# Leaving out the products with a tile of zeros inside attention

### Which function is being tuned?

```python
def attn(x):                     # 16 heads of 8, 4 groups of keys and values
    x = x + global_latent_attn(rmsnorm(x, norm1_w), ...)   # causal softmax(q k / sqrt(8)) v
    x = x + local_gqa_attn(rmsnorm(x, norm2_w), ...)       # 0 <= i - j < 32
    return x

x = layernorm(hidden + attn(hidden))
x = layernorm(x + ffn(x))        # shared + sum of the chosen two experts' silu(x g) * (x u) d
```

### What does the change do?

The table of places is emptied, so `warm` issues neither products nor the wait for a side bank. Nothing else differs.

```diff
-WARM = {('turn_parts', 3, 2): (7, 0), ('weigh', 37): (6, 1), ('score', 138): (2, 0), ('score', 168): (4, 0), ('score', 177): (3, 0), ('score', 192): (3, 0), ('turn_tokens', 14): (3, 0), ('wo', 35): (3, 0), ('score', 248): (4, 0), ('choose_rank', 3): (9, 0), ('score', 265): (15, 0), ('score', 277): (3, 0), ('wo', 50): (3, 0), ('score', 308): (4, 0), ('wo', 57): (4, 0), ('weigh', 170): (4, 0), ('wo', 59): (7, 0), ('turn_tokens', 17): (10, 0), ('fill_gate', 4): (6, 0), ('turn_parts', 17, 2): (3, 0), ('score', 316): (3, 0), ('score', 4): (3, 0), ('turn_parts', 2, 2): (16, 0), ('weigh', 135): (1, 1), ('weigh', 150): (6, 0)}
+WARM = {}
```

### Where does the old version spend its time?

The page is one execution under the profiler, slowest core; times in us unless marked ns, Lnnn a source line. Parts: engine busy times, 40 slices in busy tenths (PEclk is TensorE's granted clock), DMA queues, the critical chain, the costliest instruction groups (busy, mean ns, idle before and its releaser), DMA issues. The chain is left out here.

```text
span 664.7 us, 17265 instructions
## 1 busy us (share of the span) xinstructions
PE 569.6 (86%) x6466; PEld 330.3 (50%) x6466; DVE 477.6 (72%) x1275; ACT 445.4 (67%) x633; POOL 377.1 (57%) x427
## 2 busy tenths in 40 slices
PE   2597899999999898888999989798968999999970
PEld 1132233243444234443333334346758999999860
DVE  3656678768997578978579799369764668644984
ACT  3476888878777887767887576562726875275553
POOL 2548555645545544544243677852687756777581
PEclk9999999899999999999999999799997999999995
DMA  8433402980000000000000011110223131255434
GB/s 233 195 132 131 132 1 65 313 281 5 2 7 4 1 18 5 18 5 19 17 2 6 7 38 38 42 36 2 36 65 111 45 103 46 71 133 161 138 104 126
DMA packets 56577, 48.08 MB, mean 72 GB/s; under 512 B 27392, under 2 KB 53664, under 8 KB 55840
## 3 DMA queue, kind: packets, MB, share of 16 engines
q1 hardware_dynamic: 45408, 35.64, 18.7%
q0 software_dynamic: 4352, 9.05, 4.1%
q10 hardware_dynamic: 6736, 2.30, 1.3%
HBM read 35.30 MB, written 28.98 MB: 97 GB/s over the span
## 5 line engine op out<-in xcount | busy, mean ns | idle before, releaser
L972 ACT ACTIVATE prob<-ps_s 128x1024 f32<-128x1024 f32 x320 | 308.5, 1025 | 86.9 <-PE ps_s L1343 62.8
L1391 PE MATMUL ps_v<-prob,va 128*32 128x512 f32 x1152 | 154.1, 614 | 5.7 <-POOL prob L860 5.7
L1343 PE MATMUL ps_s<-qs,ks 32*128 32x512 f16 x576 | 99.5, 391 | 24.3 <-ACT prob L972 17.1
L1343 PEld LDWEIGHTS ps_s<-qs,ks 32*128 32x128 f16 x576 | 24.5, 91 | 134.8 <-ACT prob L972 95.3
L1618 POOL DMA_INDIRECT y_rows<-y,to_row x72 | 70.7, 982 | 29.2 <-issue 17.3
L860 POOL TENSOR_SCALAR_AFFINE_SELECT prob<-prob 128x1024 f32<-128x1024 f32 x64 | 68.7, 1093 | 21.2 <-ACT prob L972 20.9
L1861 PE MATMUL ps_gu<-rows_t,expert_weights 128*128 128x128 f32 x576 | 72.3, 280 | 0.3 <-ACT expert_weights L1678 0.3
L1861 PEld LDWEIGHTS ps_gu<-rows_t,expert_weights 128*128 128x128 f32 x576 | 69.1, 196 | 0.5 <-issue 0.5
L1655 ACT ACTIVATE gated<-ps_gu 128x512 f32<-128x512 f32 x46 | 27.4, 596 | 50.5 <-PE ps_gu L1861 33.8
L1757 DVE TENSOR_TENSOR hidden_t<-ps_gu,gated 128x512 f32<-128x512 f32 x46 | 31.7, 689 | 37.9 <-ACT gated L1655 36.2
L1892 PE MATMUL ps_y<-weights,hidden_t 128*128 (+1 forms) x368 | 50.3, 280 | 5.2 <-DVE hidden_t L1757 5.1
(11 more groups left out here) (229 smaller groups left out, 1027.2 us busy)
## 6 DMA issues: line engine op xcount, KB each, us to landing
x_rows<-in_blank SPq DMA_DIRECT2D x8, 2112.0 KB, 13.5
rows<-x_rows SPq DMA_DIRECT2D x72, 66.0 KB
chosen_y<-y_rows SPq DMA_DIRECT2D x8, 512.0 KB, 5.0
weights<-in_weights SPq DMA_DIRECT2D x1, 3456.0 KB, 13.3
vd<-v_rows SPq DMA_DIRECT2D x128, 4.0 KB
out<-result ACTq DMA_DIRECT2D x8, 256.0 KB, 2.3
marked<-in_hidden SPq DMA_DIRECT2D x3, 512.0 KB, 5.5
r_in<-in_hidden SPq DMA_DIRECT2D x6, 256.0 KB, 2.9
```

The costliest lines, as they stand in the source:

```text
L972: act.activation(probs_at(n, 0, SLOT_COLS), scores_at(n, 0, SLOT_COLS), ACT.Exp, scale=HD ** -0.5 / GAIN ** 2).then_inc(exped, 1)
L1343: last = pe.matmul(scores_at(n, j * BANK, BANK).rearrange("p (r q) -> p r q", r=REP), ks[b % QUERY_BATCHES][rows, kt * P:(kt + 1) * P], qs ...
L1391: last = pe.matmul(bank[g * VW:(g + 1) * VW, :, :], va[b % VALUE_BATCHES][:, kt, g, :], probs_at(n + g // 2, g % 2 * BANK, BANK).rearrange ...
```

### What were the times without the change?

| | |
|---|---|
| time, median of 3 runs (lowest to highest) | 668.7 us (668.64 to 669.18) |
| profiled execution, its own time | 666.47 us |
| its span | 664.7 us |
| PE busy | 569.6 us, 86% |
| DVE, ACT, POOL busy | 72%, 67%, 57% |
| mean granted clock of PE | 0.971 |
| PE busy between 400 and 480 us | 71.3 of 80 us |
| PE busy between 496 and 664.7 us | 141.9 of 168.7 us |
| scores of global attention (L1343), PE | 576, 99.5 us, 391 ns each |
| weighings of global attention (L1391), PE | 1152, 154.1 us, 614 ns each |
| exponentials (L972), ACT | 320, 308.5 us, 1025 ns each |

### What did the forecast say?

The prediction took PE as attention's fullest engine, with short gaps mostly waiting for ACT's exponentials. A clock loss of 12 to 17 us against 5 to 8 us given back made about 8 us slower: 677 us, range 666 to 690.

### What happened to the run time?

Run time went up by 0.82%.

The kernel without the products takes 672.5 us in the median of nine executions (671.6 to 676.3). The kernel before takes 668.2 us over the nine executions that it is compared with. The ratio is 1.0082, with a 95% interval of 1.0055 to 1.0108: 5.5 us slower. The profiled execution took 672.59 us, its span is 670.8 us, its mean granted clock 0.950 against 0.971. That of the kernel before was a good one: over 32 executions of it the mean clock has a median of 0.966 (0.956 to 0.971), over the nine of the kernel after 0.953 (0.938 to 0.958). Executions over 1.5% above the fastest of the same kernel are left out of every ratio.

The account below looks back on a forecast made before the run.

Parts of the forecast that it names:

- The bursts hold the clock, and without them PE's clock falls: In attention, a 2 us window with PE busy only 1.1 us is followed by lower clock, costing 1.7 us of PE's work.
- Ten to fifteen more low stretches, 17 to 25 us of PE's work: Without the bursts, ten to fifteen more stretches of reduced PE clock, each worth 1.7 us, 17 to 25 us of work.
- Above all after 340 us, where 16 of the 25 bursts lie: The added low-clock stretches come at the start, where 19 products stand close together, and above all after 340 us.
- The gaps absorb about a third, 12 to 17 us of loss are left: PE's idle gaps take up about a third of the 17 to 25 us lost, leaving 12 to 17 us.
- give-back: Time on the path returned by removing the products, forecast at 5 to 8 us.
- The products themselves hold back 5 to 8 us: About half the bursts run straight into the next PE operation, perhaps holding back some 20 us, 5 to 8 on the path.
- The score behind the burst of 15 starts at the same moment without it: After the 3.4 us burst PE still waited 0.7 us for ACT, so removing it would not move the next score.
- the forecast 4.1 us: PE's idle time ahead of the score behind the burst of 15, once that burst is gone.
- 677 us, range 666 to 690: Predicted time of the whole kernel without the products; chance 0.78 of slower by over 0.2%, 0.16 of faster.
- The forecast 8 us: Net slowdown of the kernel: 12 to 17 us lost to the clock against 5 to 8 us given back.

### Why was the prediction right in its direction, and which terms were off?

The main cause is the granted clock of TensorE. Without the products of zeros PE is idle for 89 us of attention instead of 68, its clock falls from 2.4 to 1.2 GHz in eight stretches of attention (44.4 us) instead of three (13.7 us), and at the start it rises 9 us later. In the profiled pair that costs PE 19.7 of the 35.4 us that the products took, and attention ends 6.3 us later. Five findings carry this. Over nine executions without the products the mean clock was 0.938 to 0.958, over 32 with them 0.956 to 0.971. The products' waits, kept without the products, gave nothing back (678.6 us). With the three bursts of the start kept (and one more), the clock rose at 35.4 us, nearly as before, and where ACT's exponentials had started 1.5 us later than before they were 0.2 us late. With the 15 late bursts alone this lag was 2.7 us at 340 us and still 2.7 us at the end of attention, in an execution whose clock was 0.963. And among executions of that one program the time went from 667.9 us at a clock of 0.966 to 677.5 us at 0.953, with not one instruction changed. The last finding alone would not say which came first, a slow PE or a low clock. At 362 us of the kernel without products the order is plain: the clock fell at 361.6 us, and the exponentials' lag rose from 2.3 us to 5.2 us behind it. What the findings do not show is that a stop of a given length makes the clock fall: between 50 and 55 us PE stops for 0.53, 0.53 and 0.84 us in both kernels, and the clock fell at 54.4 us without the products and held with them. The Trainium skill, "TensorE: Matmul & The Clock Gate", part 1, says of the window in which activity is measured that it "doesn't reset when your kernel starts"; that agrees with the same stops having two outcomes and with one program drawing several clocks, though no run here shows the window itself.

Point by point:

- *The bursts hold the clock, and without them PE's clock falls.* Right, shown as above for the kernel as a whole. Of the eight low stretches five follow stops of 1.0 to 2.2 us where products had stood; two had their like before, and the one at 54.4 us came with stops that were there before. The same page, section "A second HAM failure mode: psum-queue depth-cycling", tells of a kernel whose clock swings because PE idles briefly and often. The trace agrees that short gaps can be enough: in the kernel before, the clock fell at 127.4 us after two of only 0.48 and 0.43 us. They need not be: the same two gaps left it at 1.00 in the kernel without the products.
- *Ten to fifteen more low stretches, 17 to 25 us of PE's work.* The count was wrong; the size was right for the profiled pair. It is five more and a late start; but several are long, up to 10.2 us. (44.4 - 13.7 + 9) / 2 = 19.9 us of PE's work, and PE's busy time gives 19.7. The profiled execution of the kernel before had a clock at the top of its range, though. By the median clocks, 0.966 and 0.953, the low clock grew by 17 us over the span, which with the 9 us at the start makes an estimated 13 us of PE's work.
- *Above all after 340 us, where 16 of the 25 bursts lie.* There are 15. In the profiled pair the exponentials were 3.0 us late by then, and 3.3 us more came after. But a kernel with all ten early bursts in place was 2.3 us late at 352 us in its one execution, so how the loss divides is not shown beyond the start.
- *The gaps absorb about a third, 12 to 17 us of loss are left.* The 12 to 17 us were too high. With a give-back of 4 to 5 us (next point) and a net loss of 5.5 us, the clock's cost on the path is about 10 us. Of the profiled pair's 19.7 us that is half, of the 13 us by the median clocks three quarters. So it stays open whether the gaps absorb more than a third or PE's loss in a usual execution is less than 17 us. The trace shows one way in which a loss is absorbed. At 362 us the low clock put ACT 2.9 us later, and by 371 us 1.9 us of that had gone: ACT was to wait there for DVE's mean (a step of a later chunk's normalisation) in any case, 3.48 us before and 1.59 us after. Over the whole kernel that wait shrank from 20.0 to 17.4 us. This is ACT's list of waits in the kernel after (us in total, times, longest):
```profile
ACT prob L972 <- PE ps_s L1343: 67.3, 76, 4.4
ACT prob L972 <- PE ps_s L1335: 26.0, 18, 5.4
ACT rstd L943 <- DVE mean L1023: 17.4, 12, 3.6
```
In the kernel before:
```profile
ACT rstd L943 <- DVE mean L1023: 20.0, 12, 3.6
```
- *The products themselves hold back 5 to 8 us.* A little high, by an estimate. With all bursts halved, 59 products fewer made 2.0 us at an equal mean clock (0.960 to 0.965), 4.5 us when scaled to 132; the burst of nine at 355 us held back 0.7 of its 2.1 us. An equal mean clock is a rough match: at 0.952 to 0.958 the median was 672.0 us without products, 672.0 us with the bursts halved (73 products) and 674.2 us with the late 82 alone. The products of a burst are not alike: with every burst doubled the 132 added ones cost 16 us.
- *The score behind the burst of 15 starts at the same moment without it.* Right in that ACT sets the moment. After the change everything is 3.3 us later there, the score too (375.04 us instead of 371.72), and PE sits idle for 2.15 us ahead of it, waiting for ACT. It is not the forecast 4.1 us, since a low clock had made the work ahead of it late. The timeline of the kernel after:
```profile
372.50 0.39 PE L1343 MATMUL ps_s<-qs,ks 32*128 32x512 f16 x2
...
375.04 0.42 PE L1343 MATMUL ps_s<-qs,ks 32*128 32x512 f16 x2 [2.15 <-ACT prob L972]
```
and the clock was at 0.82 of full speed from 374 to 376 us and at 0.50 in the 2 us behind.
- *677 us, range 666 to 690.* Measured 672.5 us against 668.2 us, by the ratio 5.5 us slower. The forecast 8 us were 5.5 us; by the estimates above both the cost of the clock and the give-back came out smaller, the cost by more.

What stays open is by how much the number of low stretches in one execution is a matter of chance. The kernel with four bursts kept had 51 us of low clock in the profiled attention, more than with none; within its ten executions, and within the nine of the kernel without products, the time changes little with the clock (0.07 and 0.14 us per us of low clock, where the kernel with the late bursts has 0.43). So where the low stretches lie may count as much as their sum; no run shows that by itself.

### What carries over to other kernels?

Idle work for TensorE is cheap where it fills a gap and dear where it outlasts it: here half of each burst kept the mean clock at 0.961, against 0.966 with the whole bursts and 0.953 with none, at the same time as with the whole, and doubling the bursts cost 16 us. To judge such products, add up the slowed matmuls (busy time removed less busy time saved, 19.7 us here), not the count of gaps, and then follow one operation of the next engine through both traces, since a part of the loss, here an estimated quarter to half, ends in waits that were there anyway. And look at the mean clock of many executions before reading one trace against another: the same program spread over 10 us with its clock.

### What did the runs show of the hardware that was not expected?

The clock can fall after short gaps that come close together: after 0.48 and 0.43 us, with PE busy for 1.1 of the 2 us from 124 us, it was 0.50 at 128 us. The same gaps need not have the same outcome. These two left the clock at 1.00 in the kernel without products, and three of 0.53, 0.53 and 0.84 us were followed by a fall at 54.4 us there and by none in the kernel before.

Low stretches also move from one execution to the next, with the same work on PE. With only the nine products at 355 us left out, PE gets the same instructions as in the kernel before until then; yet the clock rose at 34.0 us instead of 35.2, and low stretches appeared at 153 and 276 us. And halving the bursts left the time the same (ratio 1.0005) but made it uneven: three of ten executions lost about 5 us together with 0.01 of mean clock.
